# Plain cross-attention weighing in two column parts, key and value stores awaited at their loads, and hash experts in groups of four, three and one tiles

**Profiler page.** How to read it: one execution, slowest core, us unless ns; L and a number is a source line. 1 busy time by engine, 2 the same in 40 slices (tenths; PEclk the granted TensorE clock), 3 DMA queues, 4 the chain that set the end, 5 groups by cost and what they waited for, 6 DMA issues and landing times. The chain is left out here.

```text
span 5392.1 us, 98761 instructions
## 1 busy us (share of the span) xinstructions
PE 4117.5 (76%) x37627; PEld 1555.8 (29%) x37627; DVE 3548.3 (66%) x9738; ACT 2665.4 (49%) x3551; POOL 773.0 (14%) x990
## 2 busy tenths in 40 slices
PE   4966899944699999999964899999997865562215
PEld 2333344433222222222243222222223533231102
DVE  5544666667788888888445888888872366764213
ACT  2522566643256666666712788888883021121001
POOL 0000000001100000000002000000000005777772
PEclk9977999977689999999976799999998887786657
DMA  0021000042401113111004221221101400000000
GB/s 15 1 82 24 12 13 12 5 162 89 162 20 31 30 26 84 30 34 30 6 7 134 62 41 42 41 42 42 41 22 17 150 34 10 13 14 13 13 13 8
DMA packets 141955, 219.48 MB, mean 41 GB/s; under 512 B 52533, under 2 KB 106900, under 8 KB 139354
## 3 DMA queue, kind: packets, MB, share of 16 engines
q1 hardware_dynamic: 96994, 184.66, 12.8%
q0 software_dynamic: 20480, 10.53, 1.3%
q10 hardware_dynamic: 24008, 17.98, 1.1%
HBM read 160.78 MB, written 52.28 MB: 40 GB/s over the span
## 5 line engine op out<-in xcount | busy, mean ns | idle before, releaser
L1770 ACT ACTIVATE probs<-ps 128x1024 f32<-128x1024 f32 x1632 | 1593.1, 1024 | 442.1 <-PE ps L1710 436.9
L1825 DVE CUSTOM_DVE_ANT_0 junk<-ps,mask 128x512 bf16<-128x512 f32 (+1 forms) x1664 | 1039.2, 668 | 127.1 <-PE ps L1664 89.1
L1726 PE MATMUL ps<-probs,vstack 128*18 128x512 f32 x6528 | 875.7, 600 | 0.0
L1664 PE MATMUL ps<-kturned,qturned 49*64 49x512 bf16 (+3 forms) x5178 | 791.1, 391 | 57.2 <-DVE maxima L1825 21.7
L1825 DVE CUSTOM_DVE_ANT_0 junk<-ps,nothing 128x512 bf16<-128x512 f32 (+1 forms) x1080 | 670.1, 657 | 131.5 <-PE ps L1664 131.3
L3480 POOL DMA_INDIRECT line<-table,index x640 | 618.2, 966 | 565.4 <-DVE index L3873 370.8
L1710 PE MATMUL ps<-qturned,kturned 53*64 53x512 bf16 x6528 | 626.3, 395 | 21.1 <-ACT probs L1770 13.6
L1664 PEld LDWEIGHTS ps<-kturned,qturned 49*64 49x64 bf16 (+1 forms) x5178 | 217.0, 103 | 876.9 <-issue 412.3
L1695 PE MATMUL ps<-maskT,split 64*128 64x512 bf16 x1632 | 321.3, 384 | 2.6 <-DVE maxima L1825 2.5
L1710 PEld LDWEIGHTS ps<-qturned,kturned 53*64 53x64 bf16 x6528 | 186.6, 104 | 414.1 <-issue 254.2
L3616 PE MATMUL ps<-ident,attended 128*128 128x128 f32 x8 | 3.8, 475 | 388.3 <-DVE attended L3897 388.3
(11 more groups left out here) (735 smaller groups left out, 5372.7 us busy)
## 6 DMA issues: line engine op xcount, KB each, us to landing
vstack<-values_heads SPq DMA_DIRECT2D x128, 229.5 KB, 4.9
mask_raw<-in_mask_BxSxS_if SPq DMA_DIRECT2D x8, 3202.0 KB, 17.7
kturned<-keys_parts SPq DMA_DIRECT2D x384, 54.0 KB
kturned<-keys_parts SPq DMA_DIRECT2D x384, 48.0 KB
table<-lines SPq DMA_DIRECT2D x51, 256.0 KB
line<-table,index POOLq DMA_INDIRECT x640, 2.3
keys_parts<-parts SPq DMA_DIRECT2D x24, 384.0 KB, 2.7
kapart<-keys_apart SPq DMA_DIRECT2D x160, 48.0 KB
```

What stands on the lines that cost most here:

```text
L1664: last = nc.tensor.matmul(ring(e)[part, 0:hi - lo], qturned[rows, h % 3, m * P + part.start:m * P + part.stop], src, start=True, stop=True ...
L1726: last = nc.tensor.matmul(k.ps[at:at + PAIR, 4, :], vstack[:, h % 2, first, t, :], probs[:, (h * KT + t) % slots, first, :], start=(t < 2) ...
L1770: nc.scalar.activation(probs[:, u % slots].rearrange("p b n -> p (b n)"), k.ps[:, bank:bank + 2, :].rearrange("p b n -> p (b n)"), ACT.Exp ...
L1825: nc.vector.tensor_tensor_reduce(junk[:, bank_of[e], 0:hi - lo], ring(e)[:, 0:hi - lo], lost, 1.0, -3.0e38, ALU.subtract, ALU.max, maxima[ ...
```

**Timings so far.**

| what | value |
|---|---|
| time, median of 3 runs | 5405.81 us (5388.31 to 5406.35) |
| the profiled execution's own time | 5394.09 us |
| its span | 5392.1 us |
| mean granted TensorE clock | 0.878 |
| busy PE, DVE, ACT, POOL | 4117.5, 3548.3, 2665.4, 773.0 us |
| GpSimd gather instructions (L3480) | 640 of 966 ns, 618.2 us |

**Reference program.**

```python
# L2_xattn
q = (x @ q_w + q_b).reshape(b, n, h, d)
kv = (context @ kv_w + kv_b).reshape(b, s, 2, h, d)
attn = softmax(where(context_mask, -inf, q @ k * scale))
out = attn @ v ...  @ proj_w + proj_b
...
# L3_xattn: five positions per query and head are gathered from the context's keys and values
sk = 0.5 * (w0 * gather(K, i0) + w1 * gather(K, i1)); sv = ...
ctx = softmax(Q . sk) . sv;  x = x + ctx @ Wo + bo
# L3_ffn, x_flat is layernorm(x)
h = mod(x_flat[:, :2].sum(axis=1).astype(int32), 8)
sel = [h, mod(h + 1, 8)]
for e in range(8):
    w = any(sel == e) / 2
    out += w * (relu(x_flat @ W1[e] + b1[e]) @ W2[e] + b2[e])
```

**Modification.** In `cross` without a transposed mask the steps alternate by single units: one unit's scores, its pieces, then one half (256 query columns) of the weighing that was due. ScalarE's copies always take the second piece of a chunk's pair. `context_sides` returns the semaphores of its stores instead of waiting, its store tiles now live in the caller's stage, and `cross` waits for the key stores before its first key load and for the value stores before its first value load. The hash experts run over tiles 0 to 3, 4 to 6, and 7 alone; the posts of tiles 4, 5 and 6 lie between the experts of the first group, and the post of tile 7 follows the end of the second group.

```diff
-def context_sides(k, ctxT, wk, wv, bk, bv, joins=0):
+def leaving(s, joins):
+    return (s.sb("parts", [P, 3, 3, BANK], BF16), s.sb("vall", [P, H // 2, 2, KT, 2, HD + 1]),
+            s.sb("apart_parts", [P, 2, 2, BANK], BF16) if joins else None)
+
+def context_sides(k, ctxT, wk, wv, bk, bv, joins=0, outer=None):
...
-            for i in range(3):
-                sp.wait_ge(parts_stored[i], 16 * ((len(groups) - i + 2) // 3))
             if joins:
                 apart_out(joins - 1)
-                for i in range(2):
-                    sp.wait_ge(apart_stored[i], 16 * ((joins - i + 1) // 2))
-            sp.wait_ge(values_stored, 16 * len(leave))
+            if outer is None:
+                for sem, count in keys_there + values_there:
+                    sp.wait_ge(sem, count)
+    return keys_there, values_there
...
-COPIED = {0: 0, 4: 1, 6: 0, 10: 1}
+COPIED = {0: 1, 4: 1, 6: 1, 10: 1}
...
     for g in range(HALVES * KT // 2):
-        out += [("scores", 2 * g)] + spread[2 * g] + [("behind_weighing",)] + late.pop(g, []) + spread[2 * g + 1] + [("behind_scores",)]
+        then = late.pop(g, [])
+        if by_unit:
+            for u in range(2):
+                out += [("scores", 2 * g + u)] + spread[2 * g + u] + [e + (u,) for e in then if e[0] == "weigh"]
+            out += [e for e in then if e[0] != "weigh"]
+        else:
+            out += [("scores", 2 * g)] + spread[2 * g] + [("behind_weighing",)] + then + spread[2 * g + 1] + [("behind_scores",)]
...
+    by_unit = maskT is None
...
+                if h == 0:
+                    for sem, count in there[0]:
+                        sp.wait_ge(sem, count)
                 keys(h, 0)
...
+                if h == 0:
+                    for sem, count in there[1]:
+                        sp.wait_ge(sem, count)
                 values(h)
...
             def weigh(e):
+                cols = slice(BANK // 2 * e[3], BANK // 2 * (e[3] + 1)) if by_unit else slice(0, BANK)
...
-                pe.wait_ge(probs_ready, h * KT + ts[-1] + 1)
+                    pe.wait_ge(probs_ready, h * KT + ts[-1] + 1)
                 for t in ts:
                     for first in range(2):
                         at = 32 * (2 * first + t % 2)
-                        last = nc.tensor.matmul(k.ps[at:at + PAIR, 4, :], vstack[:, h % 2, first, t, :],
-                                                probs[:, (h * KT + t) % slots, first, :],
-                                                start=(t < 2), stop=(t >= KT - 2), skip_group_check=True)
+                        last = nc.tensor.matmul(k.ps[at:at + PAIR, 4, cols], vstack[:, h % 2, first, t, :],
+                                                probs[:, (h * KT + t) % slots, first, cols],
+                                                start=(t < 2 and cols.start == 0), stop=(t >= KT - 2), skip_group_check=True)
...
                 elif e[0] == "scores":
-                    for u in (e[1], e[1] + 1):
+                    for u in range(e[1], e[1] + (1 if by_unit else 2)):
...
+GROUPS = ((0, 4), (4, 3), (7, 1))
...
-    for half in range(CHUNKS_OF_T):
+    for half in range(len(GROUPS)):
         out.append(("prepare", half))
         for e in range(HASHED):
             out.append(("expert", (half, e)))
-            if half == 0 and e % 2 == 1:
+            if half == 0 and e in (1, 3, 5):
                 out.append(("post", CHUNK + e // 2))
         out.append(("finish", half))
+        if half == 1:
+            out.append(("post", NT - 1))
...
-                    nc.tensor.matmul(k.ps[:, c, :], hw1[:, e, c * P:(c + 1) * P], hTc[:], start=True, stop=True).then_inc(tensor_done, 1)
+                    nc.tensor.matmul(k.ps[:, c, 0:wide], hw1[:, e, c * P:(c + 1) * P], hTc[:, 0:wide], start=True, stop=True).then_inc(tensor_done, 1)
```

More of the change, by code:

```diff
@@ L1184, in context_sides @@
         rest = s.sb("rest", [P, 3, BANK])
-        parts = s.sb("parts", [P, 3, 3, BANK], BF16)
-        vall = s.sb("vall", [P, H // 2, 2, KT, 2, HD + 1])
+        parts, vall, apart_parts = outer or leaving(s, joins)
         if joins:
             apart = s.sb("apart", [P, 2, BANK])
-            apart_parts = s.sb("apart_parts", [P, 2, 2, BANK], BF16)
         leave = {5: 0, 9: 24, len(groups) - 1: 40}
@@ L1209, in context_sides @@
         apart_stored = [s.sem(f"apart_stored{i}") for i in range(2)]
+        keys_there = [(parts_stored[i], 16 * ((len(groups) - i + 2) // 3)) for i in range(3)]
+        keys_there += [(apart_stored[i], 16 * ((joins - i + 1) // 2)) for i in range(2) if joins]
+        values_there = [(values_stored, 16 * len(leave))]
         block = s.block()
@@ L1434, in both_of, with programme @@
     return [[("piece", h, i), ("piece", h, i + 1)] for i in range(first, last, 2)]
-def programme():
+def programme(by_unit):
     n = len(pieces())
@@ L1456, in programme, with cross @@
     for g in range(HALVES * KT // 2):
-        out += [("scores", 2 * g)] + spread[2 * g] + [("behind_weighing",)] + late.pop(g, []) + spread[2 * g + 1] + [("behind_scores",)]
+        then = late.pop(g, [])
[5 more added lines that the diff above has]
+            out += [("scores", 2 * g)] + spread[2 * g] + [("behind_weighing",)] + then + spread[2 * g + 1] + [("behind_scores",)]
     for g in sorted(late):
-        out += late[g]
+        for e in late[g]:
+            out += [e + (u,) for u in range(2)] if by_unit and e[0] == "weigh" else [e]
     return out
-def cross(k, q, out, mask8=None, maskT=None):
+def cross(k, q, out, mask8=None, maskT=None, there=((), ())):
     nc = k.nc
@@ L1467, in cross @@
     slots = 6
-    steps = programme()
+    by_unit = maskT is None
+    steps = programme(by_unit)
     ring_at, last_piece, bank_of, use_of, uses = {}, {}, {}, {}, [0] * OPENING
@@ L1715, in weigh @@
             def weigh(e):
-                _, h, i = e
+                h, i = e[1:3]
                 ts = range(2 * i, min(2 * i + 2, KT))
[L1718 to L1721, removed]
-                pe.wait_ge(probs_ready, h * KT + ts[-1] + 1)
+                cols = slice(BANK // 2 * e[3], BANK // 2 * (e[3] + 1)) if by_unit else slice(0, BANK)
+                if cols.start == 0:
+                    if i == 0:
+                        pe.wait_ge(values_loaded[h % 2], 64 * (h // 2 + 1))
+                        if h:
+                            pe.wait_ge(sums_taken, h)
+                    pe.wait_ge(probs_ready, h * KT + ts[-1] + 1)
                 for t in ts:
@@ L1725, in weigh @@
                         at = 32 * (2 * first + t % 2)
-                        last = nc.tensor.matmul(k.ps[at:at + PAIR, 4, :], vstack[:, h % 2, first, t, :],
-                                                probs[:, (h * KT + t) % slots, first, :],
-                                                start=(t < 2), stop=(t >= KT - 2), skip_group_check=True)
-                last.then_inc(weighed, 1)
+                        last = nc.tensor.matmul(k.ps[at:at + PAIR, 4, cols], vstack[:, h % 2, first, t, :],
+                                                probs[:, (h * KT + t) % slots, first, cols],
+                                                start=(t < 2 and cols.start == 0), stop=(t >= KT - 2), skip_group_check=True)
+                if cols.stop == BANK:
+                    last.then_inc(weighed, 1)
             def add_up(e):
@@ L1742, in _ @@
             whole, quarters = [slice(0, P)], [slice(0, 64), slice(64, P)]
-            parts = quarters if maskT is None else whole
+            parts = quarters if by_unit else whole
             for e in steps:
@@ L1747, in _ @@
                 elif e[0] == "behind_weighing":
-                    parts = whole if maskT is not None else quarters
+                    parts = whole
                 elif e[0] == "behind_scores":
@@ L1780, in ahead @@
                 nc.scalar.activation(twins[:, twin[e] % TWINS, :], ring(e), ACT.Relu).then_inc(ring_free[bank_of[e]], 1)
-            following = 1
             for e in steps:
                 if e[0] == "scores":
[L1785 to L1791, removed]
+                    for u in range(e[1], e[1] + (1 if by_unit else 2)):
+                        exponentials(u)
                 elif e in twin:
@@ L1796, in _ @@
                     nc.scalar.copy(qturned[:, e[1] % 3, :], ring(e).bitcast(BF16)[:, 0:BANK]).then_inc(ring_free[bank_of[e]], 1)
-                elif e[0] == "weigh" and e[2] == WEIGHS - 1:
+                elif e[0] == "weigh" and e[2] == WEIGHS - 1 and e[-1] != 0:
                     h = e[1]
@@ L1972, in cross_attention @@
         scale_by(k, q[:], HD ** -0.5)
+        outer = leaving(s, JOINS)
         with Stage(nc) as g:
             ctxT = g.sb("ctxT", [P, SP])
-            context_sides(k, ctxT, wkv[:, 0:D], wkv[:, D:2 * D], key_bias[:], bias[:, 1, :], JOINS)
-        cross(k, q, out)
+            there = context_sides(k, ctxT, wkv[:, 0:D], wkv[:, D:2 * D], key_bias[:], bias[:, 1, :], JOINS, outer)
+        cross(k, q, out, there=there)
```

(62 more changed lines are left out.)

**Outcome.**

| what | before | after |
|---|---|---|
| time, median | 5405.78 us (5388.31 to 5406.35, 4 runs) | 5313.87 us (5307.04 to 5317.52, 4 runs) |
| the profiled execution's span | 5392.1 us | 5305.1 us |
| TensorE instructions (matmuls) | 37627 | 40979 |
| busy PE, DVE, ACT | 4117.5, 3548.3, 2665.4 us | 4117.7, 3551.9, 2683.1 us |

The account below looks back on a forecast made before the run. GpSimd's gather paces the last layer; in the plain cross-attention no engine is saturated, they stall one another. 5405.8 - 48 (last layer) - 9 (stores) - 30 (cross-attention) = 5318.8 us; predicted 5318, 8 times in 10 between 5275 and 5360.

Parts of the forecast that it names:

- The last layer: Behind the last gather only tile 7's post and eight quarter-width experts remain, plus preparation and finishing: 48 us saved.
- The stores: Before the plain cross-attention, clearing moves ahead and key loads wait for key stores alone: about 9 us saved.
- The plain cross-attention: Evenly spaced pieces and half weighings recover a quarter to a third of ScalarE's idle time: 3% or 30 us.
- The way to the other side: In the plain cross-attention, split weighing costs 0.12 us more per unit, 98 us in 816 units, ending at 5447 us.
- The early wait for the exponential: In the plain cross-attention, a weighing's first half stands one unit closer to its exponential, within 0.12 us more per unit.

**Why the prediction was right in sum, and where its terms were off.**

**The sum.** Forecast were 5318 us, between 5275 and 5360; measured were 5313.9 us. The main cause of the gain is the shorter end: after the last gather only tile 7's post and one group of one tile are left. From the last gather's issue to the end it took 95.6 us before and 42.2 after, 53 of the 87 us between the two profiled spans; the plain cross-attention gave 31 more. With the experts alone put back into two groups of four, that stretch was 94.7 us again and the kernel took 5356.1 us.

**The last layer, forecast 48 us, measured 53.4.** The mechanism was right: the gather paces the layer, its pace is untouched, and what stands behind it scales with the width. From the end of tile 7's post (the step that finishes its attention) to the program's end the prediction gave 27 to 40 us, and its 48 us saved mean 32; it came to 27 us (5278.1 to 5305.1). The prediction's own terms, two experts at 3.4 us, six at 1.9 and twice 5 us around them, add up to 28 us, so it took more than it had worked out. Only the first three of the sixteen blocks ran at the low clock (granted 0.50, the level of 1.2 GHz), 1.7 us and more each; the others took 0.9 us at a granted clock of 1.00 (2.4 GHz). Its other claim, that the three-tile group ends some 10 us before the last gather lands, held with 17 us.

**The stores, forecast 9 us, measured 3 to 6.** This step failed in its size. The prediction said that the clearing of the key tile moves ahead once nobody waits for the value store. It starts 13.4 us behind the issue of the value store before and 7.0 us behind it after. The last key store used to be issued 5.0 us behind the value store, with the key store just ahead of it landed (2955.8 us), in 0.83 us; now it follows directly and takes 4.54 us to issue, and the stage cannot end before that. It also lands 12.1 us after its start in place of 7.2, only 0.2 us behind the value store, and the first key load waits 2.5 us for it. So the other half of the step failed too: waiting for the key stores alone did not spare the wait for the value store's transfer. With the waits put back, the first score piece came 106.8 us behind the weight load, against 104.2 us in the changed kernel and 108.6 before. The Trainium skill, page "DMA: Bandwidth & Descriptors", section "Issuing engines are not separate DMA queues", calls the sequencer's time to start a DMA "usually small relative to the DMA itself"; here it was 4.54 us of the 12.1 us to the landing of this store, which is not small, and 0.83 of 7.2 us before.

**The plain cross-attention, forecast 30 us, measured 31.3.** A unit here is one context tile: TensorE computes its scores, ScalarE takes their exponential, and a weighing multiplies the exponentials of two units with the values. In between TensorE computes pieces of the next scores, which VectorE reads, and for some of them ScalarE, through a ring of three PSUM banks. The prediction said that no engine is saturated, that they stall one another because TensorE works in bursts, and that evenly spaced pieces and half weighings recover a quarter to a third of ScalarE's idle time. In the 600 us from 3212 to 3812 us ScalarE's busy time per 200 us rose from 173.9 to 181.2 us, which is 28% of its 26.1 us of idle time. TensorE's matmuls show it as well (us of the stretch, TensorE's busy time, then those of its weight loads, VectorE, ScalarE and GpSimd, the granted clock, the DMA share and GB/s); the rows are the kernel before, the changed kernel, and three others (the kernel before with its weighings split, the changed kernel with whole weighings, the changed kernel with the old choice of copies):

```profile
3412.00:3612.00 200.00, 188.08 (x1880) 47.55 (x1872) 165.95 (x545) 173.64 (x208) 6.11 (x24) 1.00 0.22 42
3412.00:3612.00 200.00, 194.19 (x2566) 63.52 (x2564) 169.55 (x563) 181.42 (x214) 6.39 (x26) 1.00 0.20 43
3412.00:3612.00 200.00, 188.36 (x2490) 65.74 (x2492) 166.30 (x546) 173.55 (x209) 6.13 (x24) 1.00 0.19 42
3412.00:3612.00 200.00, 173.06 (x1736) 46.45 (x1734) 153.44 (x505) 161.00 (x192) 6.09 (x24) 1.00 0.17 36
3412.00:3612.00 200.00, 186.71 (x2406) 58.18 (x2404) 160.95 (x529) 171.61 (x202) 6.12 (x24) 1.00 0.18 37
```

From the first piece to the end of the stage TensorE was busy 1030.8 of 1,100 us before and 1033.2 of 1,066 us after: the same work, with 69 us of idle time before and 33 after (the ends of matmuls are modelled, so busy time is good for comparing kernels and not for its exact size). But the prediction names only even spacing and halves, puts no price on which piece ScalarE copies, and takes the edits for one smooth effect. They are not additive at all, and the two that it names lose time without the third, so it is in part luck that 30 us met 31.3. The same stage took, in us, with TensorE's idle time in 200 us (mean from 3212 to 3812 us):

| order of steps | weighing | copied piece | stage | idle |
|---|---|---|---|---|
| pairs of units | whole | old choice | 1118.3 | 12.1 |
| pairs of units | halves | old choice | 1120.7 | 12.0 |
| pairs of units | whole | always the second | 1118.5 | 13.8 |
| single units | whole | always the second | 1203.5 | 26.3 |
| single units | halves | old choice | 1150.5 | 12.9 |
| single units | halves | always the second | 1087.0 | 5.9 |

Single units without the halves cost 85 us, because four pieces come with no weighing between them and the ring of three banks blocks TensorE (its matmuls waited 113 us in 1,000 for VectorE, against 5 before). Single units with halves but the old choice of copies cost 32 us, because ScalarE holds the bank that the next unit needs until it is through with an exponential (TensorE's matmuls waited 43 us in 1,000 for ScalarE's copies, against 7 before). Of these six combinations only all three edits together gain. Two combinations were not tried: single units with whole weighing and the old copies, and pairs of units with halves and always the second piece. So it is not shown that the single units are needed for the gain.

**The way to the other side, that the split costs 0.12 us more per unit and the program ends at 5447 us.** That end did not come. Splitting alone, with nothing else changed, added 2.4 us to the stage, and the kernel took 1.0010 times as long (1.0000 to 1.0020). The number of matmuls costs next to nothing there: a whole weighing of eight matmuls holds TensorE for 0.98 us (3400.76 to 3401.74 before), and its two halves back to back, sixteen matmuls, for 0.99 us (3402.09 to 3403.08 with the split alone). A half that stands by itself in the changed kernel holds it for 0.56 us (3400.67 to 3401.23), so two of them take 0.14 us more. That comes with standing apart, and its cause is open. The Trainium skill, page "TensorEngine Tiling (Array Packing)", section "Instruction Overhead", gives "~60 cycle overhead" for a matmul. By that figure alone, 25 ns at 2.4 GHz, the 3264 added matmuls would be an estimated 82 us. The traces do not agree: at a granted clock of 0.99 to 1.00 the eight more back to back took 0.01 us, and the stage 2.4 us.

**The early wait for the exponential.** The prediction saw that a first half stands one unit closer to the exponential that it needs. That wait exists, at most 44.5 us in 1,000. But the scores' wait for exponentials fell from 103.4 to 19.4 us in the same 1,000, so that TensorE's weight loads waited less for ScalarE's exponentials than before. The wait for VectorE to free a ring bank fell from 271 to 101 us; this sum is no measure of the gain, as the split alone brought it to 136 us with the stage no shorter.

**What to carry to other kernels.**

When several engines are each nine tenths busy and wait for one another, look at the distance between the instructions that feed the same small ring, and not only at the amount of work: four pieces with no weighing between them for three banks cost 85 us, twice as many weighing matmuls 2.4 us. Test such edits together as well as one by one: halves alone and the choice of copies alone were worth nothing here, single units with either of them did harm, and the three together took 31 us off. And when a paced stream such as a gather ends last, make what stands behind its last piece as small as that piece, and put the rest of the work ahead of it, as long as it fits.

**What the runs showed of the hardware that was not expected.**

The time to issue a store depends on what was issued just ahead of it: the same 128-partition key store took 0.83 us to issue 5.0 us behind a 1.6 MB value store, with the key store just ahead of it landed, and 4.54 us directly behind a key store and that value store, and it held the queue for that time. With the waits put back but the store issued ahead of them it took 4.54 us again.

Twice as many matmuls for the same columns cost TensorE almost nothing back to back, 0.99 us for sixteen of 256 columns against 0.98 us for eight of 512, but 0.56 us for eight of 256 columns standing by themselves.
